# Routed experts with a fixed region per expert in the scattered buffer, and the choice, ranks and writes in four groups of tiles

**Profile.** The page is one execution under the profiler, slowest core; times in us unless marked ns, Lnnn a source line. Parts: engine busy times, 40 slices in busy tenths (PEclk is TensorE's granted clock), DMA queues, the critical chain, the costliest instruction groups (busy, mean ns, idle before and its releaser), DMA issues. The chain is left out here.

```text
span 1401.8 us, 21846 instructions
## 1 busy us (share of the span) xinstructions
PE 1121.0 (80%) x6799; PEld 809.7 (58%) x6799; DVE 765.1 (55%) x1788; ACT 385.6 (28%) x951; POOL 467.2 (33%) x571
## 2 busy tenths in 40 slices
PE   0258887770599996578999999999987999598988
PEld 0256775670377774254655655656655999455555
DVE  8966664131122222455657557665560677478885
ACT  0333331010122221223334333333322444222221
POOL 4942100016200001612223222312013677466665
PEclk9999999555699998757769678788668999799999
DMA  6007000012211121424415335245015000000000
GB/s 229 2 5 267 0 0 1 1 57 82 72 61 61 57 62 45 97 52 96 99 37 116 78 67 108 60 81 109 27 62 161 1 0 0 1 1 15 15 7 23
DMA packets 53885, 81.08 MB, mean 58 GB/s; under 512 B 9024, under 2 KB 46216, under 8 KB 52656
## 3 DMA queue, kind: packets, MB, share of 16 engines
q1 hardware_dynamic: 50608, 71.71, 19.9%
q0 software_dynamic: 3200, 8.43, 1.9%
HBM read 52.23 MB, written 27.62 MB: 57 GB/s over the span
## 5 line engine op out<-in xcount | busy, mean ns | idle before, releaser
L2021 DVE TENSOR_REDUCE fa_nm<-fa_ps 128x2 f32<-128x514 f32 x128 | 83.0, 690 | 85.7 <-PE fa_ps L2263 84.9
L1276 PE MATMUL ex_ps<-we_raw,ex_xT 128*128 x320 | 118.1, 493 | 0.0
L1814 ACT ACTIVATE fa_eT<-fa_ps 128x512 f32<-128x512 f32 x128 | 73.5, 591 | 76.7 <-PE fa_ps L2316 73.8
L3064 PE MATMUL qf_ps<-qf_wg,qf_xT 128*128 128x352 f32 x272 | 89.1, 476 | 2.1 <-ACT qf_xT L2905 1.4
L2263 PE MATMUL fa_ps<-fa_ks,fa_qs 64*128 64x258 f32 x256 | 74.1, 423 | 19.4 <-DMA fa_ks<-fa_qk_rows 14.6
L2263 PEld LDWEIGHTS fa_ps<-fa_ks,fa_qs 64*128 64x128 f32 x256 | 53.3, 273 | 45.4 <-issue 29.1
L448 PE MATMUL tk_ps<-tk_u,tk_qb 64*32 64x64 f32 x1024 | 21.8, 259 | 70.9 <-POOLq L315 56.8
L2316 PE MATMUL fa_ps<-fa_qs,fa_ks 66*128 66x256 f32 x256 | 72.9, 380 | 6.9 <-ACT fa_eT L1814 6.9
L1213 DVE COPY ex_hT<-ex_ps 128x384 f32<-128x384 f32 x40 | 22.3, 558 | 100.1 <-PE ex_ps L1285 100.1
L3064 PEld LDWEIGHTS qf_ps<-qf_wg,qf_xT 128*128 128x128 f32 x272 | 50.2, 193 | 36.9 <-DVEq L2988 6.6
L1276 PEld LDWEIGHTS ex_ps<-we_raw,ex_xT 128*128 128x128 f32 x320 | 55.7, 194 | 22.4 <-issue 1.7
(11 more groups left out here) (442 smaller groups left out, 2542.5 us busy)
## 6 DMA issues: line engine op xcount, KB each, us to landing
we_raw<-in_L_ffn_W SPq DMA_DIRECT2D x24, 384.0 KB, 8.1
fa_qs<-fa_qk_rows SPq DMA_DIRECT2D x16, 514.0 KB, 8.1
fa_ks<-fa_qk_rows SPq DMA_DIRECT2D x32, 257.0 KB, 9.4
x_rows<-tk_zero SPq DMA_DIRECT2D x1, 5120.0 KB, 18.9
ex_xin<-x_rows SPq DMA_DIRECT2D x40, 128.0 KB
y_rows<-ex_y SPq DMA_DIRECT2D x40, 128.0 KB, 1.7
fa_rsb<-fa_rs_rows SPq DMA_DIRECT2D x32, 132.0 KB, 2.9
fa_qk_rows<-fa_qhl SPq DMA_DIRECT2D x32, 128.5 KB
```

The costliest lines, as they stand in the source:

```text
L1276: last = mm(ps[:, bank + t % 2, 0:HD], xT[:, t % 2, k, :], raw[:, ds(e, 1), m, k * HD:(k + 1) * HD], start=(k == 0), stop=(k == KC - 1))
L1814: cp(eT[:, j % 8, :], ps[:, ST + j % 2, :], ACT.Exp).then_inc(z["e_ready"], 1)
L2021: nc.vector.tensor_reduce(nm[:, :, j], ps[:, b:b + 2, 0:TOK], AX.X, ALU.max, negate=True).then_inc(z["max_done"], 1)
L3064: last = mm(ps[:, GB + 2 * g + a, 0:HALF], xT[:, k, :], wg[:, g, k, a * HALF:(a + 1) * HALF], start=(k == 0), stop=(k == KC - 1))
```

**Starting point.**

- time, median of 3 runs: 1396.67 us (1396.17 to 1405.76)
- the profiled execution: its own time, its span: 1404.39 us, 1401.8 us
- TensorE busy, share of the span: 1121.0 us, 80%
- VectorE busy: 765.1 us, 55%
- ScalarE busy: 385.6 us, 28%
- GpSimd busy: 467.2 us, 33%
- mean granted TensorE clock: 0.849 of full speed
- the expert loop's first matmul: at 367.01 us

**Reference program.**

```python
def _L0_ffn_ref(x, Wr, W1, W2, W3):
    ...
    xf = x.reshape(-1, C)
    gate_logits = xf @ Wr
    w, idx = jax.lax.top_k(gate_logits, TOP_K)
    w = jax.nn.softmax(w, axis=-1)
    comb = jnp.sum(w[:, :, None] * jax.nn.one_hot(idx, NUM_EXPERTS, dtype=w.dtype), axis=1)
    h = jnp.einsum('nc,ech->neh', xf, W1)
    g = jnp.einsum('nc,ech->neh', xf, W3)
    y = jnp.einsum('neh,ehc->nec', jax.nn.silu(h) * g, W2)
    out = jnp.einsum('nec,ne->nc', y, comb)
    return out.reshape(B, T, C)
```

**Change tried.**

- `x_rows` grows from 40 to 137 tiles: each expert has a fixed region of 17 tiles, and one tile more is the target of tiles that no expert owns. `y_rows` stays packed in 40 tiles. The zero fill in the tokenizer is nine DMAs in place of one.
- Logits, choice, ranks and addresses are computed in four groups of tiles (0 to 3, 4 to 7, 8 to 11, 12 to 16). Each group's logits have a PSUM bank of their own. The address of a row in `x_rows` (`into`) needs only its rank and a constant base; GpSimd waits for each group's addresses before that group's writes.
- The expert counts, the list of tiles with their owners and the row addresses of the tiles (`row_i`) are computed behind the last group; SyncE reads each tile's row address into a register before it loads the tile.
- The packed addresses (`pos_i`), by which the next stage reads `y_rows`, are computed behind that.
- GpSimd clears the spent semaphores after the constants in place of before them.

Cut below: declarations, and removed lines that stand in the kernel above.

```diff
--- before.py
+++ after.py
@@ -190,10 +190,13 @@
             for dst, src in loads:
                 sp.dma_start(dst, src).then_inc(fetched, 16)
             sp.wait_ge(pst, 2)
-            sp.dma_start(x_rows.rearrange("(t p) l -> p t l", p=P), bc(zero[:, :], 1, NT)).then_inc(emptied, 16)
+            for lo in range(0, ROW_TILES, REGION):
+                n = min(REGION, ROW_TILES - lo)
+                sp.dma_start(x_rows[lo * P:(lo + n) * P, :].rearrange("(t p) l -> p t l", p=P), bc(zero[:, :], 1, n)
+                             ).then_inc(emptied, 16)
             sp.wait_ge(cls_in, 16)
             sp.wait_ge(fetched, 16 * len(loads))
-            sp.wait_ge(emptied, 16)
+            sp.wait_ge(emptied, 16 * -(-ROW_TILES // REGION))
 
         @block.scalar
         def _(act):
@@ -967,6 +970,8 @@
 NJ = HD // P
 NT = (2 * BATCH * TOK + NE * (P - 1)) // P
 XBUFS = 4
+REGION = -(-BATCH * TOK // P)
+ROW_TILES = NE * REGION + 1
 
 
 def routed_experts(nc, mem, w, d, loads, sem, sb, pb):
...
@@ -1030,12 +1043,16 @@
         def _(sp):
             for dst, src in loads:
                 sp.dma_start(dst, src).then_inc(z["fetched"], 16)
-            sp.wait_ge(z["scattered"], 16 * 2 * TILES)
+            sp.wait_ge(z["owned"], 1)
+            rows = [None] * NT
 
             def load(t):
+                rows[t] = nc.sync.value_load(row_i[0:1, t:t + 1], min_val=0, max_val=(ROW_TILES - 1) * P)
+                if t == 0:
+                    sp.wait_ge(z["scattered"], 16 * 2 * TILES)
                 if t >= XBUFS:
                     sp.wait_ge(z["xt_ps"], t - XBUFS + 1)
-                sp.dma_start(xin[:, t % XBUFS, :], x_rows[t * P:(t + 1) * P, :]).then_inc(x_in[t % XBUFS], 16)
+                sp.dma_start(xin[:, t % XBUFS, :], x_rows[ds(rows[t], P), :]).then_inc(x_in[t % XBUFS], 16)
 
             for t in range(XBUFS):
                 load(t)
@@ -1055,7 +1072,6 @@
             pool.sem_inc(z["norm_ready"], 1)
             reciprocal_deviation(nc, pool, mem, s, (slice(2, TILES),))
             pool.sem_inc(z["norm_ready"], 1)
-            clear_spent(pool, mem)
             g = nc.gpsimd
 
             s(g.memset(ones[:, :], 1.0))
@@ -1068,15 +1084,17 @@
             s(g.affine_select(out=valid[:, CLS:TILES], in_=valid[:, CLS:TILES], compare_op=ALU.is_ge, fill=0.0,
                               base=BATCH - 1, pattern=[[0, 1]], channel_multiplier=-1))
             s(g.iota(nth[:, :], [[1, NT]], base=0, channel_multiplier=0, allow_small_or_imprecise_dtypes=True))
+            s(g.iota(base[:, :], [[REGION * P, NE]], base=1, channel_multiplier=0, allow_small_or_imprecise_dtypes=True))
             s.wait()
             pool.sem_inc(z["const_ready"], 1)
-
-            pool.wait_ge(z["placed"], 1)
+            clear_spent(pool, mem)
+
             for t in range(TILES):
                 n = rows_of(t)
+                pool.wait_ge(z["placed"], 1 + sum(t >= hi for _, hi in GROUPS))
                 for a in range(2):
                     g.indirect_dma_start(out=x_rows[:, :],
-                                         out_offset=bass.IndirectOffsetOnAxis(ap=pos_i[0:n, a, t:t + 1], axis=0),
+                                         out_offset=bass.IndirectOffsetOnAxis(ap=into[0:n, a, t:t + 1], axis=0),
                                          in_=xn[0:n, t, :], in_offset=None).then_inc(z["scattered"], 16)
 
         @block.scalar
@@ -1124,33 +1142,116 @@
             s(nc.vector.memset(lg[:, :, NE:NE + 6], LOW))
             s(nc.vector.memset(rep[:, :, 2:8], LOW))
             dve.wait_ge(z["norm_ready"], 1)
-            for u in range(BATCH):
+
+            def rows_normalised(u):
+                if u == BATCH:
+                    normalise(nc, mem, CLS, xn[:, CLS, :]).then_inc(z["xn_ready"], 1)
+                    return
+                if u == 1:
+                    dve.wait_ge(z["norm_ready"], 2)
                 normalise(nc, mem, 2 * u, xn[:, 2 * u, :])
                 normalise(nc, mem, 2 * u + 1, xn[:, 2 * u + 1, :]).then_inc(z["xn_ready"], 1)
...
+
+            def choose(g):
+                lo, hi = GROUPS[g]
+                dve.wait_ge(z["lg_ps"], BATCH + 1 if hi == TILES else hi // 2)
+                s(nc.vector.tensor_copy(lg[:, lo:hi, 0:NE],
+                                        ps[:, LB + g, 0:(hi - lo) * NE].rearrange("p (t e) -> p t e", e=NE)))
+                s.wait()
+                for t in range(lo, hi):
+                    s(nc.vector.max(out=top[:, t, :], in_=lg[:, t, :]))
+                s.wait()
+                s(nc.vector.tensor_copy(rep[:, lo:hi, 0:2], top[:, lo:hi, 0:2]))
+                s.wait()
+                for t in range(lo, hi):
+                    s(nc.vector.match_replace(out=lr[:, t, :], in_to_replace=rep[:, t, :], in_values=lg[:, t, :],
+                                              imm_value=TAKEN))
+                s.wait()
+                s(tt(lr[:, lo:hi, 0:NE], lr[:, lo:hi, 0:NE], lg[:, lo:hi, 0:NE], ALU.is_lt))
+                s.wait()
+                if g == 0:
+                    dve.wait_ge(z["const_ready"], 1)
+                s(tt(sel[:, lo:hi, :], lr[:, lo:hi, 0:NE], bc(valid[:, lo:hi], 2, NE), ALU.mult))
+                s.wait()
+                dve.sem_inc(z["sel_ready"], 1)
+
+            rank = ps[:, RB, 0:T1 * NE].rearrange("p (t e) -> p t e", e=NE)
+
+            def place_rows(g):
+                lo, hi = GROUPS[g]
+                dve.wait_ge(z["rank_ps"], g + 1)
+                s(tt(place[:, lo:hi, :], rank[:, lo:hi, :], bc(base[:, :], 1, hi - lo), ALU.add))
+                s.wait()
+                dve.sem_inc(z["rank_read"], 1)
+                s(tt(place[:, lo:hi, :], place[:, lo:hi, :], sel[:, lo:hi, :], ALU.mult))
+                s.wait()
+                s(nc.vector.tensor_reduce(pos[:, 0, lo:hi], place[:, lo:hi, :], AX.X, ALU.max))
+                s(nc.vector.tensor_reduce(pos[:, 1, lo:hi], place[:, lo:hi, :], AX.X, ALU.add))
+                s.wait()
+                s(tt(pos[:, 1, lo:hi], pos[:, 1, lo:hi], pos[:, 0, lo:hi], ALU.subtract))
+                s.wait()
+                s(ts(into[:, :, lo:hi], pos[:, :, lo:hi], -1.0, 0.0, ALU.add, ALU.max))
+                s.wait()
+                dve.sem_inc(z["placed"], 1)
+
+            for u in range(4):
+                rows_normalised(u)
+            choose(0)
+            rows_normalised(4)
+            rows_normalised(5)
+            choose(1)
+            place_rows(0)
+            rows_normalised(6)
+            rows_normalised(7)
+            rows_normalised(8)
+            choose(2)
+            place_rows(1)
+            choose(3)
+            place_rows(2)
+            place_rows(3)
+
+            s(ts(cnti[:, :], rank[:, TILES, :], float(P - 1), None, ALU.add))
             s(tt(wt[:, :, :], lg[:, :, 0:NE], top[:, :, 0:1].broadcast_to([P, TILES, NE]), ALU.subtract))
             s.wait()
             dve.sem_inc(z["d_ready"], 1)
...
+            s(ts(cnti[:, :], cnti[:, :], 7, None, ALU.logical_shift_right))
+            s.wait()
+            s(nc.vector.tensor_copy(cnt[:, :], cnti[:, :]))
+            s.wait()
+            s(nc.vector.tensor_tensor_scan(ends[:, :], ones[:, 0:NE], cnt[:, :], 0.0, ALU.mult, ALU.add))
+            s.wait()
+            s(tt(past[:, :, :], bc(nth[:, :], 2, NE), bc(ends[:, :], 1, NT), ALU.is_ge))
+            s.wait()
+            s(nc.vector.tensor_reduce(owner[:, :], past[:, :, :], AX.X, ALU.add))
+            s(tt(behind[:, :, :], past[:, :, :], bc(ends[:, :], 1, NT), ALU.mult))
+            s.wait()
+            s(nc.vector.tensor_reduce(begin[:, :], behind[:, :, :], AX.X, ALU.max))
+            s(ts(owner_i[:, :], owner[:, :], float(NE - 1), None, ALU.min))
+            s.wait()
+            s(tt(begin[:, :], nth[:, :], begin[:, :], ALU.subtract))
+            s.wait()
+            s(stt(begin[:, :], owner[:, :], float(REGION), begin[:, :], ALU.mult, ALU.add))
+            s.wait()
+            s(ts(row_i[:, :], begin[:, :], float(ROW_TILES - 1), float(P), ALU.min, ALU.mult))
+            s.wait()
+            dve.sem_inc(z["owned"], 1)
+
+            s(tt(delta[:, :], ends[:, :], cnt[:, :], ALU.subtract))
+            s.wait()
+            s(stt(delta[:, :], delta[:, :], float(P), base[:, :], ALU.mult, ALU.subtract))
+            s.wait()
+            s(ts(delta[:, :], delta[:, :], 1.0, None, ALU.add))
+            s.wait()
+            s(tt(packed[:, :, :], sel[:, :, :], bc(delta[:, :], 1, TILES), ALU.mult))
+            s.wait()
+            s(tt(packed[:, :, :], place[:, :, :], packed[:, :, :], ALU.add))
+            s.wait()
+            s(nc.vector.tensor_reduce(pos2[:, 0, :], packed[:, :, :], AX.X, ALU.max))
+            s(nc.vector.tensor_reduce(pos2[:, 1, :], packed[:, :, :], AX.X, ALU.add))
+            s.wait()
+            s(tt(pos2[:, 1, :], pos2[:, 1, :], pos2[:, 0, :], ALU.subtract))
+            s.wait()
+            s(ts(pos_i[:, :, :], pos2[:, :, :], -1.0, 0.0, ALU.add, ALU.max))
 
```

(58 more changed lines are left out.)

**Estimate beforehand.** The prediction took the first write's start plus 34 GpSimd-paced writes (43 us) to bound the stretch before the tile loop, which is TensorE's. First write -17 us, give-back +2: -15 us, so 1382 us, range 1375 to 1392.

**After the run.** Faster: a run takes 1.1% less time than it did.

| | before | after |
|---|---|---|
| time, median of 8 runs | 1397.72 us (1394.95 to 1405.76) | 1384.12 us (1380.24 to 1389.02) |
| profiled execution: time, span | 1404.39, 1401.8 us | 1380.3, 1378.5 us |
| mean granted TensorE clock | 0.849 | 0.856 |
| VectorE, GpSimd busy | 765.1, 467.2 us | 774.1, 466.4 us |

The ratio after to before is 0.9892, 95% interval 0.986 to 0.9924: 1.08% faster, or 15.1 us of 1397.72. The executions spread over 10.8 us before and 8.8 us after, so the medians' own difference (13.6 us) is less sure than positions inside one trace. On which side of 1% the gain lies is open: the interval reaches from 0.76% to 1.40%.

A forecast was written before the change was run, and what follows sets the result against it.

The forecast's parts named there:

- the stretch: Expert stage, 279 to 367 us: bounded by the first indirect write's start plus 34 GpSimd writes at 1.27 us, 43 us.
- First write at about 304 us, 17 us earlier: GpSimd's first indirect write, after the first group's addresses, was to start at about 304 us in place of 320.81.
- 2 us given back: SyncE's four register reads around the first loads and small VectorE work beside GpSimd's writes: together 2 us lost, by estimate.
- The way to the other side: SyncE's register read and address per tile delay loads, 0.6 us per tile: +9, about 1406 us; slower by over 1%: 0.07.
- The fill of 137 tiles hidden in the first stage: Zero fill grows from 18.9 to some 65 us, over near 75 us, ahead of its stage's end at 102.8.
- The sum: Whole kernel: -17 us from the earlier first write, +2 us given back, -15 us in all, so 1382 us.

**Why the prediction was right, and where its terms were off.**

**The main cause.** The kernel is faster because GpSimd's 34 indirect writes, one every 1.27 us in both kernels, begin 19.2 us earlier and nothing else between them and the next stage grew by more than 1.7 us. With only that undone (the changed kernel with all writes held until the last group's addresses were there) the first write went back from 301.6 to 320.1 us, the next stage's start from 533.2 to 551.0, and the time to 1403.5 us, 1.0024 of the kernel before (1.0003 to 1.0045).

**That the stretch is the start of the first write plus 34 paces: right.** The prediction held the writes to be the bound and the addresses to keep ahead of them. In the changed kernel GpSimd never waits between groups; the last group's addresses were forecast for about 325 us, needed at 334, and were there at 319.85, needed at 332.64. With half the writes left out the next stage began 16.6 us earlier and the kernel took 1365.8 us, so the writes are still what is waited for.

**First write at about 304 us, 17 us earlier: right in kind, undersized.** It came at 301.57, 19.2 us earlier. The second group's logits were read at 297.8 us, as forecast (near 298), and a group's rank matmuls took 2.05 and 1.97 us, as forecast (some 2). But the choice of four tiles took from 297.81 to 299.79 us, 2 us and not 3, and the addresses from 299.95 to 301.20, 1.3 us and not 2 to 3: instructions on 32 columns took 0.19 us where the same ones on 136 columns had taken 0.30.

**2 us given back: right in sum.** The writes took 42.38 us for 33 intervals in place of 42.04, and 41.98 when they were held back, so this part is 0.3 to 0.4 us. It is not simply the amount of VectorE work beside the writes: that was 1.57 us before and 8.20 us with the writes held back, both without loss, and 17.14 us in the changed kernel. Most of it is one write of 1.22 us in place of 0.96, at 322.18 us. A VectorE instruction begun inside it at 323.00 us took 0.38 us, and 0.17 when the writes were held back and it began in the gap between two of them; both rows of the changed kernel end near 323.4 us. Timelines of the changed kernel and, behind it, of the one with all writes held back:

```profile
322.18 1.22 POOL L1096 DMA_INDIRECT x_rows<-ex_xn,ex_into  x1 [0.30 <-issue]
...
323.00 0.38 DVE L1229 TENSOR_SCALAR ex_owner_i<-ex_owner 128x40 int32<-128x40 f32 x1
```

```profile
322.88 0.17 DVE L1229 TENSOR_SCALAR ex_owner_i<-ex_owner 128x40 int32<-128x40 f32 x1
```

The Trainium skill, page "SBUF — State Buffer", section "SBUF: two separate sides", warns that descriptors of DMAs issued from GpSimd can be kept waiting by VectorE instructions that take their shared port. The pair of rows fits that, but no run isolates it, and what the traces show of such a delay is small. The other part is the start of the loop, 1.62 us: SyncE reads a register before each load, so the second tile came 1.46 us behind the first in place of 0.92, and TensorE's granted clock rose from 0.50 to 1.00 (of 2.4 GHz) later. With fixed addresses in place of register reads the last write to the third tile took 9.67 us in place of 11.54.

**The way to the other side, register reads that stretch each of 40 tiles by 0.6 us: it did not happen.** The loop from its third tile on took 177.72 us after and 177.69 us before. Four loads are in flight ahead of TensorE, which uses a tile in 4.43 us; half a microsecond more (the first five loads were issued in 5.25 us, and in 3.22 with fixed addresses: 2.03 us over four reads) hides there. The Trainium skill, page "DMA: Bandwidth & Descriptors", section "Latency and other measured facts", gives a `tensor_load` a floor of about 600 ns; if that is this register read, the trace's 0.51 us is of that size but below the floor.

**The fill of 137 tiles hidden in the first stage: right.** It was over soon after 60 us, not 75: the DMA engines' busy share in the changed kernel's windows is 1.03 from 40 to 60 us and 0.15 from 60 to 80, while the stage runs to 103.45.

```profile
40.00:60.00 20.00, 3.64 (x128) 3.42 (x128) 19.16 (x22) 3.89 (x6) 19.00 (x14) 1.00 1.03 345
60.00:80.00 20.00, 12.59 (x512) 11.55 (x512) 16.83 (x22) 9.92 (x13) 16.80 (x13) 0.91 0.15 51
```

The next stage's first load is issued at 102.76 us before and at 103.45 after; the four other kernels with the larger fill have it at 102.86, 102.85, 104.65 and 105.00 us. The two late ones had a granted clock of 0.81 and 0.77 from 80 to 102.7 us, the four others 0.92. Among these four the larger fill goes with 0.1 to 0.7 us, which single traces hardly tell apart; more than that it didn't cost.

**The sum.** -15 us was forecast. The trace gives -17.25 us at the next stage's start (533.21 against 550.46), the timed runs -15.1 us by the ratio, with an interval of about -10.6 to -19.6 us. That the timed number meets the forecast so closely is partly luck: in the trace the first write's advance was 2.2 us above the forecast, and the give-back was of the size forecast. That the profiled spans differ by 23.3 us is not the change: from the next stage's start to the end the six traces take between 842.4 and 851.3 us, with the same instructions; before it was 851.3, after 845.3. The shortest, 842.4, belongs to the kernel with fixed regions and a single group, one of the slower ones in all. What sets that spread stays open, and it limits how exactly the timed gain can be split into terms: the kernel with all writes held back was timed at 1.0024 of the kernel before, though its expert stage was as long (271.00 for 271.13 us).

**The regions by themselves.** Fixed regions with a single group took 1401.5 us, 1.0016 of the kernel before (0.9994 to 1.0038): they bring the first write 2.2 us forward within the stage and lose 1.5 us at the loop's start. They are what makes grouping possible, since a packed address needs the counts of all 17 tiles. The 2.2 us are the work on counts and bases that stood ahead of the addresses (2.12 us in the kernel before).

**What to carry to other kernels.**

Where a slow producer runs at a fixed pace behind a chain of small steps, its first item's moment is worth its full microseconds, so give it addresses that need no global sum and hand over the first part early; spend memory for that if the filling has a stage to hide in. Work out for each part when it is wanted (parts before it times the pace) and when it is ready: here four groups left 3.6 to 12.8 us of slack, and with half the writes the second and third came late. Register reads before loads cost at the loop's start, where nothing is in flight yet, and nothing once four buffers are ahead.

**What the runs showed of the hardware.**

- The single fill of before was issued in 0.45 us; of the nine fills the shortest issue took 0.45 us and the median 6.09 us, and together they kept SyncE's queue busy for 50.38 us, from 7.51 us on. SyncE issues nothing behind them in this stage, so no other DMA was held up. Timeline of SyncE in the changed kernel:

```profile
7.51 50.38 SPq L195 DMA_DIRECT2D x_rows<-tk_zero  x9
```

- TensorE's granted clock at the loop's start is the lower of its two levels (0.50, that is 1.2 GHz), and the upper one (1.00, 2.4 GHz) comes only after the first work. Before, the first transposes stand at 367.01 us and the first window of 1 us at 1.00 is 372 to 373; after, they stand at 348.43 us and that window is 356 to 357. A late second tile went with more than its own lateness: in the four traces with register reads the second tile came 1.46 to 1.62 us behind the first and the third 6.80 to 7.22 us behind it; in the two without, 0.92 and 0.89 us, and 5.76 and 5.39. From the kernel before to the changed one that is 0.54 us for the second tile and 1.30 us for the third. Traces with nearly the same second tile differ by up to 0.4 us in the third, and no run changes the second tile alone. Windows of the kernel before and, behind it, of the changed one:

```profile
371.00:372.00 1.00, 1.00 (x3) 0.63 (x2) 0.00 (x0) 0.77 (x2) 0.00 (x0) 0.50 0.00 0
372.00:373.00 1.00, 1.00 (x6) 0.56 (x5) 0.00 (x0) 0.00 (x0) 0.00 (x0) 1.00 0.00 0
```

```profile
354.00:355.00 1.00, 1.00 (x3) 0.48 (x2) 0.00 (x0) 0.00 (x0) 0.00 (x0) 0.50 0.00 0
355.00:356.00 1.00, 1.00 (x5) 0.51 (x4) 0.23 (x1) 0.00 (x0) 0.00 (x0) 0.74 0.00 0
356.00:357.00 1.00, 1.00 (x4) 0.52 (x3) 0.32 (x1) 0.00 (x0) 0.00 (x0) 1.00 0.00 0
```
